# Attention and experts in one kernel: values weighed two steps behind their scores, the fills of a step set apart

### What is the reference?

```python
x = L0_attn_x                                            # [1, 2048, 128]; 16 heads of 8
mod = (_silu(L0_c) @ L0_wmod).reshape(L0_c.shape[0], 6, 1, -1)
sa, ca, ga, sb, cb, gb = (mod[:, i] for i in range(6))   # ga, gb: kept away from zero
h = _layernorm(x, axis=-1) * (1 + ca) + sa
q, k = _rope(heads(h @ Wq.T + bq), heads(h @ Wk.T + bk)); v = heads(h @ Wv.T + bv)
scores = jnp.einsum('bhnd,bhmd->bhnm', q, k) / jnp.sqrt(jnp.asarray(d, x.dtype))
out = jnp.einsum('bhnm,bhmd->bhnd', jax.nn.softmax(scores, axis=-1), v)
x = x + ga * (merge(out) @ Wo.T + bo)
h = _layernorm(x, axis=-1) * (1 + cb) + sb
# each token goes to 2 of 8 experts: moe = sum over its experts of (h @ w_up[e]) @ w_down[e]
x = x + gb * moe(h, top_k(softmax(h @ gate_w.T), 2))
```

### Which lines change?

Each step's weighing now takes the weights of two steps before, in the middle of the step; the fills stand between scores, one in each half; `PR` has nine places of one tile, used in turn, in place of two steps of four; the copies of a unit's sums (ACT) come one exponential later. The products of the last experts are cut into ten parts, from two steps before the last unit on, at the end of a step, and the filler products (`keep_clock`) of the steps without fills are gone. Two items move by a step (`WO_AT`, `XT_AT`).

```diff
+BEHIND = 2
+WEIGHTS = 9
-WO_AT, XT_AT, LG_AT, LEXP_AT, MT_AT = (2, 1), (4, 1), (4, 3), (4, 6), (5, 3)
+WO_AT, XT_AT, LG_AT, LEXP_AT, MT_AT = (2, 2), (4, 2), (4, 3), (4, 6), (5, 3)
...
+def weights_at(v, s, j):
+    return (4 * (STEPS * v + s) + j) % WEIGHTS
...
-        PR = sb("PR", [P, 2, 4, CW])
+        PR = sb("PR", [P, WEIGHTS, CW])
...
+            LAST_FROM = UNITS * STEPS - 10
+            CUTS = [3 * k for k in range(9)] + [28, TPC * NE]
+
+            def last_experts(k):
+
+                for m in range(CUTS[k], CUTS[k + 1]):
+                    t, e = divmod(m, NE)
+                    if m == 0:
+                        pe.wait_ge(max_taken, FILLS * UNITS)
+                    if e == 0:
+                        pe.wait_ge(hm_done, TPC * (NCH - 2) + t + 1)
                     mm = nc.tensor.matmul(MB[:, 0, t * P:(t + 1) * P], HM[:, t, e, :], WE[:, e, :],
                                           start=(e == 0), stop=(e == NE - 1))
-                if s == STEPS - 1:
+                if k == len(CUTS) - 2:
                     mm.then_inc(last_y, 1)
...
-                score(v, s, 0)
                 if f < FILLS * UNITS:
                     fill(f)
-                    fill(f + 1)
+                score(v, s, 0)
+                if STEPS * v + s >= BEHIND:
+                    weigh(*divmod(STEPS * v + s - BEHIND, STEPS))
                 if item_at(v, s) and item_at(v, s)[0] != "y":
                     keep_clock(bank_free(("score", v, s, 1)), 1)
-                if v == UNITS - 1:
-                    last_experts(s)
-                elif f >= FILLS * UNITS:
-                    keep_clock(bank_free(("score", v, s, 1)), 2)
-                for j in range(1, 3):
-                    score(v, s, j)
-                weigh(*step_before(v, s))
+                score(v, s, 1)
+                if f + 1 < FILLS * UNITS:
+                    fill(f + 1)
+                score(v, s, 2)
+                if STEPS * v + s >= LAST_FROM:
+                    last_experts(STEPS * v + s - LAST_FROM)
...
-            weigh(UNITS - 1, STEPS - 1)
+            for s in range(STEPS - BEHIND, STEPS):
+                weigh(UNITS - 1, s)
...
+            def free_weights(v, s, j):
+
+                read = STEPS * v + s - (2 if j == 0 else 1)
+                if read > 0:
+                    act.wait_ge(pv_step, read)
...
-                if s == 1 and v >= 1:
-                    save_sums(v - 1, 0)
                 if (v, s) != (0, 0):
                     exp(*step_before(v, s), 3)
-                if s == 1 and v >= 1:
-                    save_sums(v - 1, 1)
-                if v > 0 or s >= 2:
-                    act.wait_ge(pv_step, STEPS * v + s - 1)
                 for j in range(3):
+                    free_weights(v, s, j)
                     exp(v, s, j)
+                    if s == 1 and v >= 1 and j < 2:
+                        save_sums(v - 1, j)
```

More of the change, by code:

```diff
@@ L214, in build @@
         TAB = EARLY[:, 2, :].rearrange("p (t n) -> p t n", t=2)
-        XN = PR[:, 0, :, :].rearrange("p a b -> p (a b)")
+        XN = PR[:, 0:4, :].rearrange("p a b -> p (a b)")
         SPREAD = MBC[:, :, :, :].bitcast(F32).rearrange("p t e n -> p (t e n)")
-        T_COS, T_SIN = ([PR[:, 1, 2 * (i % 2) + n, :] for i in range(DVE_PROJ)] + [PR[:, 0, n, :]] +
+        T_COS, T_SIN = ([PR[:, 4 + 2 * (i % 2) + n, :] for i in range(DVE_PROJ)] + [PR[:, n, :]] +
                         [SPREAD[:, (2 * i + n) * CW:(2 * i + n + 1) * CW] for i in range(2)] +
@@ L706, in weigh @@
                     col = (2 * (v % 2) + a) * VW
-                    mm = nc.tensor.matmul(XB[32 * j:32 * j + VW, :], VV[:, q, 2 * s + e, col:col + VW], PR[:, s % 2, j, :],
+                    mm = nc.tensor.matmul(XB[32 * j:32 * j + VW, :], VV[:, q, 2 * s + e, col:col + VW], PR[:, weights_at(v, s, j), :],
                                           start=(s == 0), stop=(s == STEPS - 1))
@@ L1050, in exp @@
                 bank = full(("score", v, s, j))
-                nc.scalar.activation(PR[:, s % 2, j, :], bank, ACT.Exp, scale=SCALE).then_inc(ring_taken, 1)
+                nc.scalar.activation(PR[:, weights_at(v, s, j), :], bank, ACT.Exp, scale=SCALE).then_inc(ring_taken, 1)
+            def free_weights(v, s, j):
+                read = STEPS * v + s - (2 if j == 0 else 1)
+                if read > 0:
+                    act.wait_ge(pv_step, read)
             def save_sums(v, half):
```

### What did one profiled run look like?

How to read it: one execution, slowest core, us unless ns; L and a number is a source line. 1 busy time by engine, 2 the same in 40 slices (tenths; PEclk the granted TensorE clock), 3 DMA queues, 4 the chain that set the end, 5 groups by cost and what they waited for, 6 DMA issues and landing times.

```text
span 777.4 us, 12484 instructions
## 1 busy us (share of the span) xinstructions
PE 756.3 (97%) x4619; PEld 352.6 (45%) x4631; DVE 667.2 (86%) x851; ACT 595.5 (77%) x1196; POOL 111.1 (14%) x133
## 2 busy tenths in 40 slices
PE   8999999999999999999999999999999999999996
PEld 4563444444444444445544444445544444444453
DVE  8889999999999899897799899897789989899227
ACT  5548888888888788786688788787778878788762
POOL 5560120000000002012000002004000001004012
PEclk9999999999999999999999999999999999999999
DMA  9633111100002000020002000010001000001010
GB/s 345 253 94 115 45 54 56 52 22 21 22 19 62 14 19 21 22 76 22 18 23 59 25 22 22 21 68 30 5 31 52 30 15 15 15 15 65 11 56 27
DMA packets 18018, 38.02 MB, mean 49 GB/s; under 512 B 4014, under 2 KB 4894, under 8 KB 16798
## 3 DMA queue, kind: packets, MB, share of 16 engines
q1 hardware_dynamic: 17526, 36.10, 13.9%
q10 hardware_dynamic: 432, 1.13, 0.4%
HBM read 23.47 MB, written 13.62 MB: 48 GB/s over the span
## 4 chain that ended last, share of the span: by engine, by line
PE 65%; DVE 28%; issue 6%; POOL 0%; ACT 0%; DVEq 0%; POOLq 0%
PE XB L707 22%; PE EB L682 20%; DVE TOPS L1254 20%; PE MB L659 16%; PE EB L747 2%; DVE TURNED L1277 2%; PE MB L760 1%; PE XB L580 1%; PE EB L531 1%; DVE NEGMAX L1261 1%; DVE XG L1436 1%; DVE PR L1210 1%; PE EB L715 0%; PE EB L639 0%; DVE STAT L1162 0%
## 5 line engine op out<-in xcount | busy, mean ns | idle before, releaser
L1254 DVE TENSOR_REDUCE TOPS<-MB 128x2 f32<-128x1024 f32 x512 | 605.5, 1217 | 72.0 <-PE MB L659 70.3
L1051 ACT ACTIVATE PR<-EB 128x512 f32<-128x512 f32 x1024 | 539.8, 602 | 109.7 <-PE EB L682 106.1
L707 PE MATMUL XB<-PR,VV 128*16 128x512 f32 x2048 | 269.2, 597 | 0.7 <-ACT PR L1051 0.7
L682 PE MATMUL EB<-QP,KR 35*128 35x512 f32 x768 | 215.0, 471 | 2.5 <-issue 2.2
L682 PEld LDWEIGHTS EB<-QP,KR 35*128 35x128 f32 x768 | 105.3, 187 | 181.5 <-ACT PR L1051 174.1
L659 PE MATMUL MB<-KR,QP 33*128 33x512 f32 x768 | 169.6, 492 | 6.0 <-DVE TOPS L1254 3.6
L659 PEld LDWEIGHTS MB<-KR,QP 33*128 33x128 f32 x768 | 117.8, 307 | 41.9 <-DVE TOPS L1254 40.8
L1534 POOL TENSOR_TENSOR HILO<-NEGMAX,HILO 128x8 fp32r<-128x8 f32 x31 | 6.6, 213 | 575.0 <-DVE HILO L1268 575.0
L682 PE MATMUL EB<-QP,K 35*128 35x512 f32 (+1 forms) x256 | 70.7, 466 | 0.0
L682 PEld LDWEIGHTS EB<-QP,K 35*128 35x128 f32 (+1 forms) x256 | 35.9, 189 | 62.2 <-ACT PR L1051 62.0
L707 PEld LDWEIGHTS XB<-PR,VV 128*16 128x16 f32 x2048 | 33.4, 94 | 65.0 <-ACT PR L1051 43.8
(11 more groups left out here) (199 smaller groups left out, 307.6 us busy)
## 6 DMA issues: line engine op xcount, KB each, us to landing
attn_sums<-AS SPq DMA_DIRECT2D x31, 256.0 KB
QP<-q_parts SPq DMA_DIRECT2D x124, 32.0 KB
KR<-k_parts SPq DMA_DIRECT2D x24, 128.0 KB
MBC<-masks SPq DMA_DIRECT2D x3, 1024.0 KB, 4.6
EARLY<-rope SPq DMA_DIRECT2D x4, 512.0 KB, 9.0
EARLY<-w_up SPq DMA_DIRECT2D x1, 2048.0 KB, 13.7
EARLY<-w_down SPq DMA_DIRECT2D x1, 2048.0 KB, 18.4
k_parts<-PART SPq DMA_DIRECT2D x4, 512.0 KB, 4.3
```

Source lines behind the costliest of these rows:

```text
L682: nc.tensor.matmul(bank, keys(v % NP)[at, tile * P:(tile + 1) * P], QP[at, v % NP, :], start=True, stop=True).then_inc(ring_full, 1)
L707: mm = nc.tensor.matmul(XB[32 * j:32 * j + VW, :], VV[:, q, 2 * s + e, col:col + VW], PR[:, s % 2, j, :], start=(s == 0), stop=(s == STEPS ...
L1051: nc.scalar.activation(PR[:, s % 2, j, :], bank, ACT.Exp, scale=SCALE).then_inc(ring_taken, 1)
L1254: nc.vector.tensor_reduce(TOPS[:, w % 2, :, t, n], MB[:, 2 * (f % 2):2 * (f % 2) + 2, :], AX.X, ALU.max).then_inc(max_taken, 1)
```

### How long did it take before?

| | before |
|---|---|
| time, median of 3 | 779.21 us |
| the profiled execution: its time, its span | 779.18 us, 777.4 us |
| PE busy, share of the span | 756.3 us, 97% |
| DVE busy | 667.2 us, 86% |
| ACT busy | 595.5 us, 77% |
| mean of one reduction of a fill (DVE) | 1217 ns, x512 |
| mean of one exponential (ACT) | 602 ns, x1024 |
| granted clock of TensorE, mean | 0.999 |
| weighings (PE) from 710.62 to 721.01 us start every | 2.60 us |
| the same in the last unit, where experts' products stand in each step | 2.93 us |

### Faster or slower?

The edit cost 1.9% of the run time.

The changed kernel takes 793.75 us (793.71 and 793.79) against 779.25 us (median of 4): ratio 1.0186, 95% interval 1.0167 to 1.0205, so it is 14.5 us slower. In 2 of the 4 executions of the changed kernel (with them its median would be 809.58 us) and in 8 of the 12 of the experiments, but in none of the 11 of the kernel before, TensorE's granted clock was at half of full speed for part of the time, in the three traces that show it for stretches of 61 to 82 us; the times compared here are of executions without such stretches, the rows are from parts of the traces at full clock, and what sets the stretches off was not found.

The account below looks back on a forecast made before the run. The prediction took a loop of DVE and PE, fills and reductions, to bound the changed kernel: 779.2 us, plus 5 for maxima and turn, minus 3 at the end, gives 781.5 us, with 766 to 791 in 8 of 10 cases.

Parts of the forecast that it names:

- the loop of fills and reductions: Between DVE and PE: fill 0.8 us, reductions 2.36, restart 0.24, 1.8 to the next odd fill; 2.58 to 2.62 a step.
- a loop of latency through the exponential j = 3: Plain step before: score j = 3 to weighing 1.62 us, weighing to next score 0.98, together the step of 2.60 us.
- the change takes this loop away: Plain step after: spread-out scores find their banks free; PE then needs an estimated 2.46 to 2.60 us.
- the unit's maxima and the turn: DVE's extra work on its loop with PE: maxima 0.28 us, part of the turn's 0.43, about 0.45 for each of 31 units.
- the pace and the items: Deductions from the 0.45 us a unit: 0.2 for the pace, leaving +8 us; steps with items hide a third, leaving +5.
- the end would give back 3 us: Last experts' products in parts of three, without filler: eleven steps of 2.93 us lose 0.2 each, the drain 0.7.
- The 0.7 us expected of the drain: At the kernel's end, the drain was to lose 0.7 us, part of the 3 us saved there.
- The strongest case for a gain: PE has slack, fills complete sooner: 2.53 us a step, maxima absorbed, 765 us in all; faster given chance 0.38.

### Why was the prediction wrong?

The prediction was 781.5 us with 766 to 791; the kernel took 793.75.

The main cause of the loss is a wait of ScalarE that became an instruction of its own in a loop of latency that bounds every plain step. (A step has four scores, j = 0 to 3, products of keys and queries on TensorE; four exponentials of them on ScalarE; one weighing, the products with the values; and two fills, products that VectorE reduces to maxima. A plain step has no other work.) With three banks for the scores, a score cannot start before the exponential of the score three places earlier has ended. Before, the loop ran from the score j = 3 over its exponential and the score j = 2 to the weighing and back; after, from j = 1 over its exponential and j = 0 to the weighing and back. Both consist of the same parts, so by itself the new order gives 2.60 us again. But each exponential j = 1 now also waits until its place for weights is free, the separate wait adds 0.06 us, and the plain step takes 2.66 us. Two runs show it from both sides: with the two waits of the exponentials in the other order the changed kernel takes 782.6 us (one execution; its plain steps are 2.60 us again), and the kernel before, given one needless wait at the exponential of its loop, takes 791.7 us in place of 779.2. That 782.6 us is near the forecast of 781.5 is luck: the loop through the exponentials bounds its steps too, and not the loop of fills and reductions from which the forecast was made.

Point by point:

- *That the kernel before was bound by a loop of latency through the exponential j = 3, 1.62 us plus the 0.98 of the weighing:* right, and shown by the run of the kernel before with the extra wait, which took 12.5 us more.
- *That the change takes this loop away, as scores that are spread out find their banks free:* this is the step that failed. The change moved the loop by two scores, and its steps are bound by it as before. A weighing of 0.98 us stands in the step, and the score whose bank is used again without a weighing in between is the tight one: j = 3 before, j = 1 after. The run in which half of the exponential j = 1 was left out shows it: the changed kernel then took 763.5 us, and the unit without items 20.11 us in place of 21.33. From the score j = 1 to j = 0 TensorE has too little else to do: in a plain step of the changed kernel 1.25 us pass, from 404.81 to 406.06, and for the last 0.29 us of them the weight load is idle until that exponential has ended. The Trainium skill, "Perfetto Trace Analysis", section "Optimization Strategy", says that the same gap repeating on the engine that should be saturated can mean too little SBUF or PSUM for the next tile; the trace agrees, with 0.29 to 0.37 us ahead of that load, which waits for a PSUM bank, in four of the six steps from 398 to 412 us.
- *The cost of one more wait* was not in the sum at all. It is 62 ns from the start of the separate wait to that of the exponential, and 0.06 us a step. The Trainium skill, "Perfetto Trace Analysis", section "Identifying Dependency Chains", says that an instruction that waits on several engines may get separate semaphore instructions ahead of it; the trace agrees, with 843 separate wait instructions on ScalarE in the changed kernel against 336 before.
- *That the loop of fills and reductions would set 2.58 to 2.62 us a step:* the loop exists, but was taken too long. With the exponential j = 1 halved the steps alternate between 2.44 and 2.50 us. The term that was too large is at least the length of a fill whose two products stand apart: put at 0.8 us, it was 0.73 and 0.57 us for the two fills of a plain step.
- *That the unit's maxima and the turn would add 0.45 us a unit, 5 us after the pace and the items:* not so here. At 2.66 us a step the loop of the reductions has slack and they cost nothing; at 2.60 (the waits in the other order) the step after them is 0.08 us longer, and with the half exponential 0.28 (2.75 against 2.47). The mechanism exists, smaller in size than 0.45, but on a path that does not bind in the changed kernel.
- *That the end would give back 3 us:* the steps of the last unit fell from 2.93 to 2.71 us, as predicted (0.2 each), but only seven such steps gain, 1.5 us, where eleven were counted. From the weighing in step (30, 4) on (unit 30, step 4), the changed kernel needs 56.7 us against 56.4: two weighings are now left for the drain, the work behind the last step, and cost it what the steps gave. The 0.7 us expected of the drain do not show there; up to step (1, 0) the changed kernel is ahead by 1.2 us.
- *The strongest case for a gain, a loop closing at 2.53 us a step and 765 us in all:* with half of the exponential j = 1 left out the kernel comes near it (763.5 us), so such slack is there, but the loop through the three banks for the scores stands ahead of it.

Left over: 3.4 us between the changed kernel with its waits in the other order (782.6) and the kernel before (779.2). The starts of one unit give 0.17 us a unit, some 5 us over 31 units, less the 1.2 us of the start, so about 4, near the 3.4: 0.08 behind the maxima, and 0.06 at step 7, where the score j = 0 of the next unit also waits for its shifted queries. There TensorE too has a separate wait, now inside the loop: in the changed kernel that load starts 0.71 us after the exponential j = 1 in place of 0.65. This was only read from the trace, and not tried.

### What carries over to other kernels?

Where plain steps are all equally long and every engine has idle time, look for the loop: walk from an instruction to its releaser (what ended its wait) until you are back at the same instruction one step later, and add the pieces. When an order is changed, do this again for every buffer of a ring (buffers used in turn), as here the loop moved and did not go. And keep the waits on the loop to one for each instruction. Where there have to be two, the one that comes last by time should stand on the instruction itself, and the one that is long fulfilled in a separate instruction ahead of it.

### What did the hardware show that was not expected?

A fulfilled wait ahead of an exponential is free in ScalarE's idle time: with it there, the exponential starts 0.53 us behind the start of its score, and 0.54 without it. It is not free when the wait for the scores ends last and stands in the separate instruction: then the exponential starts 0.60 us behind. At one in each step that is 12.5 us of 779. Of the two waits, the one written first in the program stayed on the exponential in all three orders tried, and the one written second became the separate instruction.

Products of scores and fills that alternate between the two row halves of the array start close together: in the plain step of the changed kernel seven of them start within 0.82 us, from 404.81 to 405.63, so a pair takes some 0.23 us. The last score ahead of a weighing takes 0.43 us up to it. TensorE was not what bound these steps, though its modelled busy time says 97%: with the same products and half of one exponential less a step took 2.47 us in place of 2.66.
